# Six layers in a software pipeline: the lists of all four engines in another order

**Profiler page.** The page is one execution under the profiler, slowest core; times in us unless marked ns, Lnnn a source line. Parts: engine busy times, 40 slices in busy tenths (PEclk is TensorE's granted clock), DMA queues, the critical chain, the costliest instruction groups (busy, mean ns, idle before and its releaser), DMA issues. The chain is left out here.

```text
span 961.5 us, 37605 instructions; the slowest of 8 cores (954.2 to 961.5 us)
## 1 busy us (share of the span) xinstructions
PE 831.4 (86%) x14714; PEld 673.5 (70%) x14714; DVE 837.0 (87%) x3314; ACT 665.1 (69%) x2474; POOL 477.7 (50%) x480
## 2 busy tenths in 40 slices
PE   6668999989989998998999877888888888888686
PEld 2346778878878887887888755766776777776553
DVE  7567998999898899989989438999999999999675
ACT  2136999999998998998999834555554555555333
POOL 1199989989988998998998310000000000000112
PEclk9667999999999999999999975555555555555599
DMA  5102022020311202121020010000000000000000
GB/s 151 51 14 77 13 75 70 22 65 13 89 40 38 78 14 64 24 78 60 12 79 13 13 30 4 4 5 4 4 5 4 4 5 4 4 5 4 1 1 11
DMA packets 16560, 30.11 MB, mean 31 GB/s; under 512 B 4200, under 2 KB 7296, under 8 KB 16384
## 3 DMA queue, kind: packets, MB, share of 16 engines
q1 hardware_dynamic: 16384, 27.71, 10.7%
HBM read 21.15 MB, written 0.26 MB: 22 GB/s over the span
## 5 line engine op out<-in xcount | busy, mean ns | idle before, releaser
L1790 DVE TENSOR_SCALAR sb_rec_scaled_w<-sb_keep_lru_w,sb_rec_state 128x128 f32<-128x128 f32 x1024 | 246.0, 280 | 1.5
L838 ACT ACTIVATE sb_lay_prob<-ps_lay_bankS,sb_lay_nmax,sb_lay_rn 128x128 f32<-128x128 f32 x384 | 170.8, 470 | 7.9 <-DVE sb_lay_nmax L1139 6.8
L968 POOL TENSOR_TENSOR sb_lay_rn<-sb_lay_floor,sb_keep_power 128x8 f32<-128x8 f32 x96 | 160.0, 1667 | 4.2
L581 PE MATMUL ps_lay_bankA<-sb_keep_wqkv,sb_lay_xs 128*128 128x512 f32 x432 | 145.1, 449 | 19.6 <-DVE sb_lay_xs L1074 10.0
L1836 DVE TENSOR_TENSOR_SCAN sb_rec_state<-sb_rec_factor,sb_rec_state 128x2 f32<-128x2 f32 x1024 | 143.2, 159 | 9.8 <-ACT sb_rec_factor L1696 5.1
L976 POOL TENSOR_TENSOR sb_lay_rot<-sb_lay_rot,sb_lay_rotb 128x512 f32<-128x512 f32 x96 | 124.6, 1309 | 0.4 <-DVE sb_lay_rotb L1096 0.4
L581 PEld LDWEIGHTS ps_lay_bankA<-sb_keep_wqkv,sb_lay_xs 128*128 128x128 f32 x432 | 75.6, 202 | 39.0 <-DVE sb_lay_rotb L1096 18.3
L1483 PE MATMUL ps_keep_a0even<-sb_rec_factor,sb_rec_scaled_w 128*32 128x1 f32 x2040 | 72.9, 202 | 27.5 <-ACT sb_rec_factor L1696 7.3
L1483 PE MATMUL ps_keep_a0odd<-sb_rec_factor,sb_rec_scaled_w 128*32 128x1 f32 x2048 | 73.3, 202 | 23.7 <-DVE sb_rec_scaled_w L1790 4.1
L1696 ACT ACTIVATE sb_rec_factor<-ps_keep_a0even 128x1 f32<-128x1 f32 x256 | 43.8, 171 | 67.8 <-PE ps_keep_a0even L1483 64.2
L1483 PEld LDWEIGHTS ps_keep_a0even<-sb_rec_factor,sb_rec_scaled_w 128*32 128x32 f32 x2040 | 51.2, 140 | 51.2 <-DVE sb_rec_scaled_w L1790 34.8
(11 more groups left out here) (353 smaller groups left out, 2179.7 us busy)
## 6 DMA issues: line engine op xcount, KB each, us to landing
sb_keep_wraw<-att_wqkv SPq DMA_DIRECT2D x36, 256.0 KB, 5.3
sb_keep_vmix<-sb_keep_vtok SPq DMA_DIRECT2D x48, 128.0 KB, 2.3
sb_lay_wo<-att_wo SPq DMA_DIRECT2D x6, 512.0 KB, 4.5
sb_lay_w<-ffn_w SPq DMA_DIRECT2D x6, 384.0 KB, 4.9
sb_keep_wraw<-moe_w SPq DMA_DIRECT2D x6, 256.0 KB, 4.6
sb_lay_w<-ffn_w SPq DMA_DIRECT2D x6, 192.0 KB, 4.8
sb_keep_scale<-att_scale SPq DMA_DIRECT2D x6, 128.0 KB, 5.3
sb_keep_lru_w<-lru_w SPq DMA_DIRECT2D x1, 576.0 KB, 8.8
```

The costliest lines, as they stand in the source:

```text
L581: last = pe.matmul(bank[:, :], xs[a][:, i % 2, :], wqkv[c][:, j, :], start=(n == 0), stop=(n == 2))
L838: last = act.activation(prob[:, place, :], bankS[:, q % 2, k * P:(k + 1) * P], ACT.Exp, bias=nmax[:, place:place + 1], scale=rn[:, i % 2, ...
L968: pool.tensor_tensor(rn[:, i % 2, j, :], floor[:, i % 2, j, :], keep["power"][:, 0:1].broadcast_to([P, HB]), ALU.pow).then_inc(rn_done, 1)
L1790: dve.tensor_scalar(scaled_w[n][:, t % 2, :], w[:, W_HF[n], :], v[n][:, t:t + 1], None, ALU.mult).then_inc(kept_scaled[n], 1)
```

**Timings so far.**

- time, median of 3 runs: 963.74 us
- the profiled execution: 963.55 us, span 961.5 us (cores 954.2 to 961.5)
- busy, share of the span: PE 86%, PE weight loads 70%, DVE 87%, ACT 69%, POOL 50%
- the layers, about 60 to 570 us of the span: all four engines nine tenths busy in most slices
- the recurrence, from about 580 us: PE 8 tenths, DVE 9, ACT 5, POOL 0; granted clock 5 tenths

**Computes.**

```python
for i in range(6):
    # shift_tokens: the second half of the features comes from the position before
    qkv = shift_tokens(x) @ Wqkv[i]               # 128 -> 3 x 1024, 16 heads of 64
    q, k = l2norm(q) * q_scale, l2norm(k) * k_scale
    q, k = rotary(q) * scale, rotary(k) / scale   # t * cos + rotate_half(t) * sin
    attn = softmax(mask(q @ k.T * 8))             # windows of 32, each sees itself and the one before
    x = (attn @ v) @ Wo[i] + x
    xs = shift_tokens(x)
    a, gate = (layernorm(xs) * g + b) @ W1[i] + b1[i]     # 2 x 341
    x = (a * gelu(gate)) @ W2[i] + b2[i] + x
```

**Change tried.** Every engine's list of the layers is put in another order, and the lags are renumbered to fit; `LAST_LAG` goes from 8 to 12, which adds steps in which an engine's entries find no item. VectorE's `rotate` is split into `rotate_cos` and `rotate_sin`, so that other entries can stand between the two. The instructions of the layers and their number are the same.

```diff
@@ -384,7 +384,7 @@
     HQ = HEADS // NQ
     UNITS = SEQ // P
     ITEMS = DEPTH * UNITS
-    LAST_LAG = 8
+    LAST_LAG = 12
     LAST = (WPB - 1) * WIN
     HALF = D // 2
     HI, LO = 0, 1
@@ -481,9 +481,9 @@
             return s - lag if 0 <= s - lag < ITEMS else None
 
 
-        GROUPS = [("u", 0, 5), ("t", 0, 2), ("t", 1, 2), ("t", 2, 2),
-                  ("p", 0, 3), ("p", 1, 3), ("t", 3, 2), ("p", 2, 3),
-                  ("p", 3, 3)]
+        GROUPS = [("p", 3, 6), ("t", 0, 4), ("u", 0, 7), ("t", 2, 4),
+                  ("p", 1, 5), ("t", 1, 4), ("p", 0, 5), ("t", 3, 4),
+                  ("p", 2, 5)]
 
         def place(name, j, i):
 
@@ -745,50 +745,50 @@
                 last.then_inc(y_ps, 1)
 
             for s in steps():
-                project_qk(s, 3, 2)
-                scores(s, 1, 3)
-                gates(s, 5)
-                ups(s, 5)
-                u = entering(s, 6)
+                turn_p(s, 3, 6)
+                scores(s, 1, 5)
+                gates(s, 7)
+                u = entering(s, 8)
                 if u is not None:
                     entry.pe_variance(pe, 2 * u + 1)
-                values(s, 1, 4)
-                project_v(s, 0, 2)
-                turn_qk(s, 0, 2)
-                ffn_output(s, 5)
-                u = entering(s, 6)
+                turn_qk(s, 0, 4)
+                ups(s, 7)
+                values(s, 1, 6)
+                project_v(s, 0, 4)
+                ffn_output(s, 7)
+                project_v(s, 1, 4)
+                u = entering(s, 8)
                 if u is not None:
                     entry.pe_spread(pe, 2 * u + 1)
-                turn_qk(s, 1, 2)
-                project_v(s, 1, 2)
-                output(s, 4)
-                turn_qk(s, 2, 2)
-                turn_p(s, 0, 3)
-                project_qk(s, 0, 1)
-                u = entering(s, 6)
+                output(s, 6)
+                project_qk(s, 0, 3)
+                u = entering(s, 8)
                 if u is not None:
                     entry.pe_candidate(pe, u)
-                mean(s, 4)
-                project_qk(s, 1, 1)
-                u = entering(s, 5)
+                turn_qk(s, 2, 4)
+                turn_p(s, 1, 5)
+                mean(s, 6)
+                project_qk(s, 1, 3)
+                u = entering(s, 7)
                 if u is not None:
                     pe.wait_ge(v_out, NV * ITEMS)
                     entry.pe_deviation(pe, u)
-                scores(s, 0, 2)
-                turn_p(s, 1, 3)
-                turn_qk(s, 3, 2)
-                variance(s, 4)
-                project_qk(s, 2, 1)
-                u = entering(s, 5)
+                scores(s, 0, 4)
+                turn_qk(s, 1, 4)
+                turn_p(s, 0, 5)
+                variance(s, 6)
+                u = entering(s, 7)
                 if u is not None:
                     entry.pe_variance(pe, 2 * u)
-                turn_p(s, 2, 3)
-                values(s, 0, 3)
-                spread(s, 4)
-                turn_p(s, 3, 3)
-                u = entering(s, 5)
+                project_qk(s, 2, 3)
+                turn_qk(s, 3, 4)
+                values(s, 0, 5)
+                project_qk(s, 3, 3)
+                spread(s, 6)
+                u = entering(s, 7)
                 if u is not None:
                     entry.pe_spread(pe, 2 * u)
+                turn_p(s, 2, 5)
 
         @block.scalar
         def _(act):
@@ -893,47 +893,47 @@
 
             act.activation(keep["x0"][:, :], x[:, 1:SEQ + 1], ACT.Copy).then_inc(ready, 1)
             for s in steps():
-                u = entering(s, 6)
-                if u is not None:
-                    entry.act_square_x(act, u)
-                copy_p(s, 3, 4)
-                gelu(s, 0, 5)
-                square(s, 3, 2)
-                gelu(s, 1, 5)
-                gelu(s, 2, 5)
-                next_weights(s, (2, 3), 2)
                 copy_o(s, 1, 4)
                 exponentials(s, 2, 3)
-                copy_qk(s, 0, 2)
-                copy_qk(s, 1, 2)
                 exponentials(s, 3, 3)
-                u = entering(s, 7)
-                if u is not None:
-                    entry.act_tanh_tanh(act, u)
                 u = entering(s, 6)
                 if u is not None:
                     entry.act_tanh(act, u)
+                square(s, 0, 1)
                 copy_qk(s, 2, 2)
-                square(s, 0, 1)
+                copy_p(s, 1, 3)
                 next_weights(s, (4, 5), 2)
-                copy_p(s, 0, 3)
+                centred_square(s, 4)
                 u = entering(s, 5)
                 if u is not None:
                     entry.act_square(act, u)
+                next_weights(s, (0, 1), 1)
                 square(s, 1, 1)
-                centred_square(s, 4)
+                copy_qk(s, 1, 2)
+                copy_p(s, 0, 3)
+                exponentials(s, 0, 2)
+                square(s, 2, 1)
+                copy_qk(s, 3, 2)
+                exponentials(s, 1, 2)
+                square(s, 3, 1)
                 u = entering(s, 5)
                 if u is not None:
                     entry.act_copy(act, u)
-                next_weights(s, (0, 1), 1)
-                copy_p(s, 1, 3)
-                copy_qk(s, 3, 2)
-                exponentials(s, 0, 2)
-                exponentials(s, 1, 2)
+                u = entering(s, 6)
+                if u is not None:
+                    entry.act_tanh_tanh(act, u)
+                copy_o(s, 0, 3)
+                affine(s, 4)
                 copy_p(s, 2, 3)
-                square(s, 2, 1)
-                affine(s, 4)
-                copy_o(s, 0, 3)
+                u = entering(s, 5)
+                if u is not None:
+                    entry.act_square_x(act, u)
+                copy_p(s, 3, 3)
+                gelu(s, 0, 4)
+                gelu(s, 1, 4)
+                gelu(s, 2, 4)
+                copy_qk(s, 0, 1)
+                next_weights(s, (2, 3), 1)
 
         @block.gpsimd
         def _(pool):
@@ -1018,30 +1018,30 @@
             for s in steps():
                 if s == 5:
                     b3_parts()
-                u = entering(s, 8)
+                floors(s, 3, 9)
+                root(s, 3, 9)
+                table_of(s, 6)
+                norm(s, 3, 9)
+                normalise(s, 2, 10)
+                ln_root(s, 11)
+                u = entering(s, 12)
                 if u is not None:
                     entry.pool_root(pool, 2 * u)
-                root(s, 0, 4)
-                add(s, 0, 4)
-                add(s, 1, 4)
-                u = entering(s, 8)
+                normalise(s, 3, 10)
+                add(s, 0, 8)
+                u = entering(s, 12)
                 if u is not None:
                     entry.pool_root(pool, 2 * u + 1)
-                floors(s, 1, 4)
-                root(s, 1, 4)
-                floors(s, 2, 4)
-                add(s, 2, 4)
-                root(s, 2, 4)
-                norm(s, 2, 4)
-                add(s, 3, 4)
-                floors(s, 3, 4)
-                root(s, 3, 4)
-                norm(s, 3, 4)
-                normalise(s, 2, 5)
-                normalise(s, 3, 5)
-                table_of(s, 2)
-                floors(s, 0, 3)
-                ln_root(s, 6)
+                floors(s, 0, 8)
+                add(s, 1, 8)
+                root(s, 0, 8)
+                floors(s, 1, 8)
+                floors(s, 2, 8)
+                add(s, 2, 8)
+                root(s, 1, 8)
+                root(s, 2, 8)
+                norm(s, 2, 8)
+                add(s, 3, 8)
 
         @block.vector
         def _(dve):
@@ -1073,7 +1073,10 @@
                 for part, src in halves(x, i % UNITS):
                     dve.tensor_tensor(xs[LO][part, i % 2, :], src, xs[HI][part, i % 2, :].bitcast(F32), ALU.subtract).then_inc(xs_done, 1)
 
-            def rotate(s, j, lag):
+            def heads_of(bank):
+                return bank[:, :].rearrange("p (h e) -> p h e", e=DH)
+
+            def rotate_cos(s, j, lag):
                 i = item(s, lag)
                 if i is None:
                     return
@@ -1085,16 +1088,21 @@
                 if i >= 2:
 
                     dve.wait_ge(t_ps, copies("t", j, i - 2) + 1)
-                part = bankA[j % 2][:, :].rearrange("p (h e) -> p h e", e=DH)
                 cos = tab[:, l % 2, u, j // 2, 0, :].unsqueeze(1).broadcast_to([P, HB, DH])
-                dve.tensor_tensor(rot[:, i % 2, j, :].rearrange("p (h e) -> p h e", e=DH), part, cos, ALU.mult).then_inc(rot_cos, 1)
+                dve.tensor_tensor(rot[:, i % 2, j, :].rearrange("p (h e) -> p h e", e=DH), heads_of(bankA[j % 2]), cos, ALU.mult).then_inc(rot_cos, 1)
+
+            def rotate_sin(s, j, lag):
+                i = item(s, lag)
+                if i is None:
+                    return
+                l, u = divmod(i, UNITS)
 
                 need(dve, added, i * NQK + j - 1)
```

(92 more changed lines are left out.)

**Forecast.** TensorE (PE), busy 115.5 of 120 us, was taken as the bound, leaving 0.75 us per step; half, 0.38 us, over 24 steps gives 9 us, so 963.7 - 9 = 954.7, about 955 us, range 942 to 974.

**Effect.** New time over old: 1.0155, so slower.

The changed kernel took 985.88 us in the median of four runs, 977.05 at the lowest; against the kernel before (963.63 us) the ratio is 1.0155, with an interval of 1.0107 to 1.0203. The median holds runs in which half of the chip ran at a lower clock; the ratio leaves them out and rests on the two undisturbed runs, 977.05 and 977.95 us, so that its interval is wide. The change costs about 15 us (0.0155 x 963.6), and by the interval 10 to 20.

A forecast was written before the change was run, and what follows sets the result against it.

The forecast's parts named there:

- The amount of work stays, and only waits can shrink.: Steady part of the layers: no instruction removed, only the rotation split in two entries, so only waits could get shorter.
- the term of 0.38 us per step: Layers: half of TensorE's 0.75 us idle time per step was to be gained, over 24 steps 9 us.
- PE limits what arrives at the end.: Layers: TensorE leaves 4.5 us idle per 120, 0.75 us per step; at most 18 us to gain, half taken.
- The waits that were named: Layers, per 120 us: GpSimd's variance root 3.7 us, VectorE's reciprocal 3.2 and diagonal 1.7; both VectorE waits should go.
- Filling and draining keep their depth, since all lags move alike.: Start and end of the layers' pipeline: no change in depth was expected from the renumbered lags.
- the expected 9 us: Whole kernel: 24 steps times 0.38 us, from 963.7 to 954.7 us.
- The recurrence behind the layers: After the layers: said to be untouched by the change.
- a pow next to a pow was no cheaper: GpSimd in the layers: the forecast saw nothing in the rows making a pow beside another pow cheaper.
- the 0.3 us that was expected: GpSimd in the layers: other work between a pow and its scaling, a 0.14 us gap, saves about 0.3 us per step.
- The stated way to the other side: Layers: one misplaced entry costs 0.7 us in every step, giving 981 us; slower by over 2% had chance 0.15.

**Why the prediction was wrong.**

The forecast was 955 us, 9 us faster, with a range of 942 to 974; the changed kernel took 977 us, outside the range and on the other side. The forecast gave half of TensorE's idle time in the layers, 0.38 us in each of 24 steps, to the new order.

**The main cause.** In the changed order GpSimd's addition over 512 columns (the fourth rotated block) runs beside VectorE's two casts of the next item's input, and in the step looked at these take 1.40 us where they took 0.47. TensorE's first projection waits for this input in every step, 11.2 us (17 times) between 120 and 480 us. With that one addition moved behind GpSimd's power of the same block, and all else as changed, the casts of the ordinary steps took 0.47 us again, TensorE's waits for them fell to 1.4 us (4 times), and the kernel took 967.23 us, 8.9 us less by the ratios (1.0155 to 1.0062). The same move was worth 9.4 us where the second cause below was already out (970.75 to 961.2 us). The converse points the same way: in the kernel before, exchanging that addition with its neighbour made the casts 1.38 us and the kernel 0.81% slower, though there VectorE's normalising products of the attention weights took 0.8 us more per step as well.

This is in line with the Trainium skill, "SBUF — State Buffer", section "SBUF: two separate sides": VectorE and GpSimd share one pair of ports, which the one that starts first holds for the whole instruction, against VectorE instructions in a two-port mode or with two SBUF inputs. This case's traces agree for GpSimd's additions and products over 512 columns: the first cast ended 0.08 us after the addition did, a product of two SBUF tensors that takes 0.17 us took 1.05 beside GpSimd's, and the rotation out of PSUM stayed at 0.68 us beside an addition. They don't agree for GpSimd's power: beside one of 1.66 us VectorE's instructions with two SBUF inputs were no longer than elsewhere (rows at the end).

**"The amount of work stays, and only waits can shrink."** This step failed, and with it the term of 0.38 us per step that was to arrive. It put the cost of new neighbours at nothing. The number of instructions stayed, but the length of some depends on what the other engine does at that moment. VectorE's two normalising products per step fell from 1.12 to 0.68 us in the mean: in the changed order GpSimd's powers run beside them, and not its additions. That saved 0.9 us of VectorE's time per step. The pair of casts grew by 0.93 us in the step shown. In the sum the ordinary step grew by 0.79 us, from 19.46 to 20.25. With the addition moved 0.37 of it came back.

**"PE limits what arrives at the end."** The waits that were named did go: VectorE no longer waits for the exponentials before its reciprocal nor for the root before its diagonal (3.2 and 1.7 us per 120 us before). They did not come through. VectorE's idle time rose from 10.4 to 13.6 us in 120, with waits in other places, and TensorE's from 4.5 to 7.9. By the lists, a step is a loop from engine to engine: input, projections, scores, maximum, exponentials, the next scores, the gates, the FFN's output, the layer's last addition, the casts, input. A wait taken out beside the loop gives nothing, and an instruction that gets longer on it costs; that the casts lie on it is what the move of the addition shows, and how much of the removed waits lay beside it wasn't measured. Busy shares above 91% said that little could be won; they did not say that the step couldn't get longer.

**"Filling and draining keep their depth, since all lags move alike."** Wrong for one line that is no lag, and this is the second cause. GpSimd's list runs one-time work on the bias of a later stage at `s == 5`, a fixed step, and the new lags are four or five higher on that engine. So the bias work, which waits 7.27 us for its transfer, came ahead of the first table of the rotation, and the first rotation waited 12.22 us. With it at step 9 the changed kernel took 970.75 us, 5.8 us less by the ratios, and 6.2 us less where the addition was already moved; in the kernel before, put early, it cost 4.2 us.

**The two together.** With both put right the kernel took 961.2 us, at 0.9997 of the kernel before (0.9986 to 1.0008). So undoing the two gives the whole loss back, and the expected 9 us did not appear even then. That the rest of the new order comes out at nothing is a balance of opposed parts: the ordinary step is still 0.42 us longer than before (19.88 us, 15 of them), the long step, in which new weights are split, is 1.2 us shorter (5 of them), and the layers' first variance root comes 3.6 us sooner. Why the ordinary step stays longer is open. In those steps VectorE's product for the softmax offset takes 0.47 to 1.05 us in place of 0.17 beside GpSimd's product, and TensorE waits 7.7 us between 120 and 480 us for the second half of the rotation, where it waited 1.8 in the changed kernel; whether removing either would bring a gain wasn't tried.

**What held.** The recurrence behind the layers took as long as before, and a pow next to a pow was no cheaper (two in a run took 3.27 us, one 1.66). Of GpSimd's two gaps of 0.14 us per step between a pow and its scaling one is gone, half of the 0.3 us that was expected, and it bought nothing, since GpSimd was idle 15 us of 120.

**The stated way to the other side** was an entry that costs 0.7 us in every step and 981 us in the end. Its size was nearly right by luck (0.79 us in the ordinary steps, the long ones got shorter, 9.0 us in all by the median of the cores, and the rest came from the filling), but the entry wasn't the one: it named the projection bank that cos and sin of the rotation hold longer, and VectorE's V copies, which come later. With the first V copy moved ahead the kernel took 974.35 us, 3.1 us less, and kept its long casts. TensorE's waits for the rotation grew only once the casts were short.

**What to carry to other kernels.**

When lists are reordered, read for each VectorE instruction out of SBUF which GpSimd instruction runs beside it before and after, above all on the instructions that release the next item; its length isn't a constant. Look in a renumbered pipeline for every step number that isn't a lag, and for one-time work that waits for a transfer. Four engines that are about nine tenths busy leave little to win and still a loop to lengthen: follow the loop once around and put the new neighbours beside each link.

**What the runs showed of the hardware beyond that.**

- GpSimd's pow over 8 columns runs 1.66 us and delays none of the VectorE instructions seen beside it. Beside the one at 342.92 in the kernel before VectorE's two differences of SBUF tensors took 0.60 us, as they did with GpSimd idle (at 301.64 in the run with the addition moved), and its two SBUF copies 0.47. Beside two pows in a run, in the changed kernel, VectorE's two products over 512 columns with both inputs in SBUF took 1.28 us together (first line VectorE, second GpSimd):

```profile
310.34 1.28 DVE L524 TENSOR_TENSOR sb_lay_prob<-sb_lay_prob,sb_lay_rsum 128x512 f32<-128x512 f32 x2
308.38 3.27 POOL L968 TENSOR_TENSOR sb_lay_rn<-sb_lay_floor,sb_keep_power 128x8 f32<-128x8 f32 x2
```

- In the kernel before one such product took 1.57 us at 325.09, beside GpSimd's product over 512 columns at 325.07. An addition of 1.27 us over 512 columns made the casts 1.18 to 1.53 us. The kernel before had a floor of 0.26 us and the start of a pow beside its casts, at 0.47 us.
- A tie is enough: GpSimd's product started at 307.93 and VectorE's 128x8 product at 307.94, and the smaller one took 1.05 us in place of 0.17.
- A filling pipeline absorbs part of a delay: 11.4 us of wait for a table in the kernel before cost 3.9 us at the first root and 4.2 us of time.
